# Two matrix products of a non-local block: plain fp32 in place of three fp32r passes

### What does this kernel compute?

```python
# g_x = g_w @ x + g_b          (128 x 1600), then averaged over windows of time:
phi   = psp(conv1x1(x, g_w, g_b))        # 1, 4, 8 and 16 windows x 25 = 725 columns
theta = conv1x1(x, theta_w, theta_b)     # 128 x 1600, transposed to 1600 x 128
f = einsum('bnc,bcs->bns', theta, phi)   # scores, 1600 x 725
f = softmax(f, axis=-2)                  # over the 1600 positions
y = einsum('bns,bsc->bnc', f, phi^T)     # the "second product"
y = softmax(y, axis=-2)                  # over the 1600 positions again
z = conv1x1(y, W_w, W_b) + x             # then batch norm and relu
```

### What was edited?

`y_group` multiplies `gT_scaled` by `probs` directly and `make_g` multiplies the weights by the window sums directly, both in fp32. The casts into high halves (ScalarE, one per image on VectorE) and the subtractions into low halves (GpSimd and VectorE) of these operands go, with the slots that held them; y and W of the output product keep their halves, y in buffers of its own. The factor 1/4 of the pooled projection moves into the activation that adds the bias. ScalarE waits at the start for the two biases alone; the batch-norm parameters and W are waited for by VectorE, in `bn_variance`, at its old place. The scaling of gT now waits for the last group of the image before.

```diff
@@ y_group
                 if c == 0:
-                    pe.wait_ge(gT_parts_ready, GC * b + q + 1)
-                wait_hi(pe, b, g)
-                pe.wait_ge(group_lo_ready_dve if g in dve_groups(b) else group_lo_ready, lo_count(b, g))
+                    wait_probs(pe, b, q)
+                    pe.wait_ge(gT_scaled_ready, GC * b + q + 1)
                 dst = y_chunk_ps(b, c)
-                for i in range(GT):
-                    t = GT * q + i
-                    hi, lo = gT_hi[0:SR, t * P:(t + 1) * P], gT_lo[0:SR, t * P:(t + 1) * P]
-                    p_hi, p_lo = slot(b, g, 0)[:, i], slot(b, g, 1)[:, i]
-                    nc.tensor.matmul(dst, hi, p_hi, start=(t == 0), stop=False)
-                    nc.tensor.matmul(dst, lo, p_hi, start=False, stop=False)
-                    mm = nc.tensor.matmul(dst, hi, p_lo, start=False, stop=(t == ST - 1))
+                for t in lot_tiles(q):
+                    mm = nc.tensor.matmul(dst, gT_scaled[0:SR, t * P:(t + 1) * P], probs[0:SR, b % 2, t, chunk(c)],
+                                          start=(t == 0), stop=(t == ST - 1))
@@ make_g
-                dst = g_ps[:, 0, 0:FINE]
                 for h in range(CH):
-                    x_hi, x_lo = probs_hi[:, Q_SLOT, h, 0:FINE], probs_lo[:, Q_SLOT, h, 0:FINE]
-                    nc.tensor.matmul(dst, gw_hi[:, h, :], x_hi, start=(h == 0), stop=False)
-                    nc.tensor.matmul(dst, gw_lo[:, h, :], x_hi, start=False, stop=False)
-                    mm = nc.tensor.matmul(dst, gw_hi[:, h, :], x_lo, start=False, stop=(h == CH - 1))
+                    mm = nc.tensor.matmul(g_ps[:, 0, 0:FINE], gw_sb[:, h, :], quad_sums[:, h, :],
+                                          start=(h == 0), stop=(h == CH - 1))
@@ scalar, opening
-                first_quad_hi()
-                act.wait_ge(weights_landed, 16 * WEIGHT_DMAS)
+                act.wait_ge(biases_landed, 16 * BIAS_DMAS)
@@ vector
-            def scale_gT_hi(b, lot):
+            def scale_gT(b, lot):
                 dve.wait_ge(gT_saved, b + 1)
                 dve.wait_ge(zinv_ready, GC * b + lot + 1)
+                if b > 0:
+                    dve.wait_ge(group_used, GROUPS * b)
                 for t in lot_tiles(lot):
                     cols = slice(t * P, (t + 1) * P)
-                    last = nc.vector.tensor_scalar(gT_hi[0:SR, cols], gT[0:SR, b % 2, cols],
+                    last = nc.vector.tensor_scalar(gT_scaled[0:SR, cols], gT[0:SR, b % 2, cols],
                                                    zinv[0:SR, t:t + 1], None, ALU.mult)
-            def scale_gT_lo(b, lot):
...
@@ vector, phase(p)
                 pair_upper(p + 1)
-                group_lo(p - 1, 7)
                 maxima(p, 2)
-                group_lo(p - 1, 10)
...
-                quad_lo(p + 1)
...
-                scale_gT_hi(p, 0)
-                first_group_hi(p)
-                scale_gT_hi(p, 1)
+                scale_gT(p, 0)
+                scale_gT(p, 1)
...
-                scale_gT_lo(p, 2)
                 residual(p - 1, 3)
-                group_lo(p, 4)
```

More of the change, by code:

```diff
@@ L40, in psp_nonlocal_kernel @@
     GROUPS = NC * GC
[L41 to L45, removed]
     BY_CHUNKS = (0, 3)
     BANK = 512
-    assert CW <= BANK and N == NC * CW and ST == GC * GT and GROUPS % SLOTS == 0
+    assert CW <= BANK and N == NC * CW and ST == GC * GT
     level_at, at = {}, 0
@@ L93, in psp_nonlocal_kernel @@
         gT = sb("gT", [P, 2, ST * P])
-        gT_hi = sb("gT_hi", [P, ST * P], F32R)
-        gT_lo = sb("gT_lo", [P, ST * P], F32R)
+        gT_scaled = sb("gT_scaled", [P, ST * P])
         probs = sb("probs", [P, 2, ST, N])
-        probs_hi = sb("probs_hi", [P, SLOTS, GT, CW], F32R)
-        probs_lo = sb("probs_lo", [P, SLOTS, GT, CW], F32R)
         neg_max = sb("neg_max", [P, ST])
@@ L113, in psp_nonlocal_kernel @@
         yzinv = sb("yzinv", [P, 1])
-        gw_hi = sb("gw_hi", [P, CH, C2], F32R)
-        gw_lo = sb("gw_lo", [P, CH, C2], F32R)
-        gw_landing = y_sb[:, 0:CH * C2].rearrange("p (h o) -> p h o", h=CH)
+        y_hi_sb = sb("y_hi_sb", [P, 2, 2, CW], F32R)
+        y_lo_sb = sb("y_lo_sb", [P, 2, 2, CW], F32R)
+        gw_sb = sb("gw_sb", [P, CH, C2])
         tw_sb = sb("tw_sb", [P, CH, C2])
@@ L159, in psp_nonlocal_kernel @@
         second_fine_lo_ready = sem("second_fine_lo_ready")
+        biases_landed = sem("biases_landed")
         weights_landed = sem("weights_landed")
@@ L191, in psp_nonlocal_kernel @@
         zinv_ready = sem("zinv_ready")
[L192 to L197, removed]
+        gT_scaled_ready = sem("gT_scaled_ready")
         group_used = sem("group_used")
@@ L237, in pair_sums_of_phi @@
                     (sums[:, REST:FINE // 2], phi[:, 0:SR], phi[:, SR:2 * SR]))
[L240 to L243, removed]
+        WEIGHT_DMAS = 2
+        BIAS_DMAS = 2
         LANDED = 2 * 16
@@ L292, in groups_through @@
             return GROUPS * b + (LAST_ORDER if b == LAST else IN_ORDER).index((c, GC - 1)) + 1
[L294 to L308, removed]
         def lot_tiles(lot):
@@ L318, in wait_probs @@
                 engine.wait_ge(derived_probs_ready, 2 * (b + 1))
[L320 to L348, removed]
         block = ctx.enter_context(nc.Block())
@@ L466, in save_phi_lo @@
                                         ALU.subtract).then_inc(phi_lo_ready, 1)
[L468 to L474, removed]
             def end_of_first():
@@ L478, in end_of_first @@
                 coarse_phi(1)
-                group_lo(0, 0)
                 pair_lower(2, 0)
                 save_phi_lo(1)
-                group_lo(0, 1)
-                group_lo(0, 2)
                 pair_lower(2, 1)
-                group_lo(0, 3)
-                group_lo(0, 4)
-                group_lo(0, 5)
             def phase(p):
-                group_lo(p - 1, 6)
-                group_lo(p - 1, 7)
-                group_lo(p - 1, 8)
-                group_lo(p - 1, 9)
                 quads(p + 1)
-                group_lo(p - 1, 10)
-                group_lo(p - 1, 11)
                 coarse_phi(p + 1)
-                group_lo(p, 0)
                 save_phi_lo(p + 1)
-                group_lo(p, 1)
                 pair_lower(p + 2, 0)
-                group_lo(p, 2)
-                group_lo(p, 3)
-                group_lo(p, 4)
-                group_lo(p, 5)
                 pair_lower(p + 2, 1)
[L509 to L528, removed]
             pool.wait_ge(bn_step, 1)
@@ L551, in _ @@
                 phase(p)
-            closing()
         @block.tensor
@@ L560, in make_g @@
                 if b == 0:
-                    pe.wait_ge(first_lo_step, 2)
-                else:
-                    pe.wait_ge(quads_hi_ready, b)
-                    pe.wait_ge(quads_lo_ready, b)
-                dst = g_ps[:, 0, 0:FINE]
+                    pe.wait_ge(first_quads_step, 2)
+                    pe.wait_ge(g_w_landed, 16)
+                else:
+                    pe.wait_ge(quads_ready, b)
                 for h in range(CH):
-                    x_hi, x_lo = probs_hi[:, Q_SLOT, h, 0:FINE], probs_lo[:, Q_SLOT, h, 0:FINE]
-                    nc.tensor.matmul(dst, gw_hi[:, h, :], x_hi, start=(h == 0), stop=False)
-                    nc.tensor.matmul(dst, gw_lo[:, h, :], x_hi, start=False, stop=False)
-                    mm = nc.tensor.matmul(dst, gw_hi[:, h, :], x_lo, start=False, stop=(h == CH - 1))
+                    mm = nc.tensor.matmul(g_ps[:, 0, 0:FINE], gw_sb[:, h, :], quad_sums[:, h, :],
+                                          start=(h == 0), stop=(h == CH - 1))
                 mm.then_inc(g_ready, 1)
@@ L680, in make_out @@
                     dst = out_ps(b, k)[:, c, 0:CW]
-                    y_hi, y_lo = probs_hi[:, Y_SLOT[pair], c], probs_lo[:, Y_SLOT[pair], c]
+                    y_hi, y_lo = y_hi_sb[:, pair, c], y_lo_sb[:, pair, c]
                     nc.tensor.matmul(dst, hi, y_hi, start=(b < LAST), stop=False)
@@ L705, in opening @@
                 make_theta(0, 0)
-                pe.wait_ge(consts_ready, 1)
                 make_g(0)
@@ L845, in _ @@
             act.dma_start(tw_sb[:], theta_wT.rearrange("(h p) o -> p h o", p=P)).then_inc(theta_w_landed, 16)
-            act.dma_start(gw_landing, g_wT.rearrange("(h p) o -> p h o", p=P)).then_inc(g_w_landed, 16)
-            act.dma_start(gb_sb[:], g_b.rearrange("(p o) -> p o", o=1)).then_inc(weights_landed, 16)
-            act.dma_start(tb_sb[:], theta_b.rearrange("(p o) -> p o", o=1)).then_inc(weights_landed, 16)
+            act.dma_start(gw_sb[:], g_wT.rearrange("(h p) o -> p h o", p=P)).then_inc(g_w_landed, 16)
+            act.dma_start(gb_sb[:], g_b.rearrange("(p o) -> p o", o=1)).then_inc(biases_landed, 16)
+            act.dma_start(tb_sb[:], theta_b.rearrange("(p o) -> p o", o=1)).then_inc(biases_landed, 16)
             act.dma_start(bn[:], bn_params).then_inc(weights_landed, 16)
```

(157 more changed lines are left out.)

5 lines of the change are left out of this document (removed).

### What did one profiled run look like?

One profiled execution on the slowest core, in us unless ns is written; L12 is line 12 of the kernel. 1 busy time (PEld: TensorE's weight loads), 2 busy tenths in 40 slices (PEclk: granted clock), 3 DMA queues, 4 the chain that ended last, 5 costly groups with the idle time before them and its releaser, 6 DMA issues.

```text
span 383.0 us, 4570 instructions; the slowest of 8 cores (378.0 to 383.0 us)
## 1 busy us (share of the span) xinstructions
PE 321.2 (84%) x1488; PEld 281.2 (73%) x1488; DVE 342.7 (89%) x534; ACT 256.1 (67%) x409; POOL 199.2 (52%) x153
## 2 busy tenths in 40 slices
PE   1868689996899798997798789996898798786796
PEld 0457479865888588976798588875898597786675
DVE  1689998999999989999999999999999989979961
ACT  1328947297675858596775958577675958684744
POOL 1240547438492756736493666627493665905300
PEclk9989968999999998998999998999999989988999
DMA  7930000000550032400441033400520011100314
GB/s 189 321 130 2 2 0 0 2 0 3 171 164 9 1 118 96 130 0 0 173 137 37 1 116 98 130 0 0 174 86 2 1 77 51 44 0 0 131 43 171
DMA packets 10646, 26.90 MB, mean 70 GB/s; under 512 B 1536, under 2 KB 2688, under 8 KB 10624
## 3 DMA queue, kind: packets, MB, share of 16 engines
q1 hardware_dynamic: 9504, 26.22, 20.5%
q10 hardware_dynamic: 1120, 0.40, 0.5%
HBM read 13.51 MB, written 13.11 MB: 69 GB/s over the span
## 4 chain that ended last, share of the span: by engine, by line
DVE 58%; PE 26%; issue 7%; ACT 3%; DMA 3%; ACTq 1%; DVEq 0%
DVE half_max L1126 11%; DVE probs_lo L1250 9%; DVE gT_lo L1226 7%; DVE gT_hi L1218 5%; PE f_ps L629 4%; DMA Ww_sb<-in_W_wT 3%; DVE theta_lo L1100 3%; PE f_ps L631 3%; PE f_ps L630 3%; DVE derived_max L1150 3%; DVE probs L1123 3%; DVE pair_sums L1260 3%; ACT probs L918 3%; DVE probs L1131 2%; DVE probs_lo L1194 2%
## 5 line engine op out<-in xcount | busy, mean ns | idle before, releaser
L473 POOL TENSOR_TENSOR probs_lo<-probs,probs_hi 121x800 fp32r<-121x800 f32 x67 | 138.7, 2083 | 74.7 <-ACT probs_hi L945 74.5
L918 ACT ACTIVATE probs<-f_ps,neg_max 121x800 f32<-121x800 f32 x72 | 66.1, 925 | 63.0 <-DVE neg_max L1139 63.0
L945 ACT CAST probs_hi<-probs 121x800 fp32r<-121x800 f32 x86 | 70.9, 859 | 4.3 <-PE pair_b L661 4.1
L629 PE MATMUL f_ps<-theta_hi,phi_hi 128*121 128x400 f32 x144 | 54.6, 379 | 20.4 <-ACT probs L918 14.8
L659 PE MATMUL pair_b<-probs_hi,gT_hi 121*128 121x400 f32 x168 | 60.0, 357 | 3.8 <-DVE probs_lo L1250 2.1
L660 PE MATMUL pair_b<-probs_hi,gT_lo 121*128 121x400 f32 x168 | 59.2, 353 | 0.0
L1126 DVE TENSOR_REDUCE half_max<-f_ps 121x1 f32<-121x800 f32 x56 | 54.0, 984 | 5.8 <-PE f_ps L631 4.9
L661 PE MATMUL pair_b<-probs_lo,gT_hi 121*128 121x400 f32 x168 | 59.0, 351 | 0.0
L630 PE MATMUL f_ps<-theta_lo,phi_hi 128*121 128x400 f32 x144 | 52.8, 366 | 0.0
L631 PE MATMUL f_ps<-theta_hi,phi_lo 128*121 128x400 f32 x144 | 52.7, 366 | 0.0
L629 PEld LDWEIGHTS f_ps<-theta_hi,phi_hi 128*121 128x121 f32 x144 | 27.9, 194 | 28.1 <-ACT probs L918 19.6
(11 more groups left out here) (151 smaller groups left out, 655.8 us busy)
## 6 DMA issues: line engine op xcount, KB each, us to landing
x_ring<-in_x SPq DMA_DIRECT2D x32, 400.0 KB, 4.7
out<-x_ring SPq DMA_DIRECT2D x30, 400.0 KB, 2.5
out<-x_ring SPq DMA_DIRECT2D x4, 200.0 KB, 1.9
tw_sb<-in_theta_wT ACTq DMA_DIRECT2D x1, 128.0 KB, 6.4
y_sb<-in_g_wT ACTq DMA_DIRECT2D x1, 128.0 KB, 8.5
Ww_sb<-in_W_wT ACTq DMA_DIRECT2D x1, 128.0 KB, 12.8
gb_sb<-in_g_b ACTq DMA_DIRECT2D x1, 0.5 KB, 8.1
tb_sb<-in_theta_b ACTq DMA_DIRECT2D x1, 0.5 KB, 9.2
```

The lines of the kernel that those rows point to most:

```text
L473: nc.gpsimd.tensor_tensor(slot(b, g, 1), group_of(b, g), slot(b, g, 0).bitcast(F32), ALU.subtract).then_inc(group_lo_ready, 1)
L629: nc.tensor.matmul(dst, hi, theta_hi[:, chunk(c)], start=True, stop=False)
L918: nc.scalar.activation(probs[0:SR, b % 2, t, chunk(2 * half, 2)].rearrange("p (c n) -> p c n", c=2), score_units(b, t)[half][0:SR, :, 0:CW ...
L945: nc.scalar.copy(slot(b, g, 0), group_of(b, g)).then_inc(group_hi_ready, 1)
```

### How long did it take before?

| | busy us | share of span |
|---|---|---|
| TensorE matmul (PE) | 321.2 | 84% |
| VectorE (DVE) | 342.7 | 89% |
| ScalarE (ACT) | 256.1 | 67% |
| GpSimd (POOL) | 199.2 | 52% |

### What did the forecast say?

TensorE was to bound the kernel instead of VectorE: 387 us less 15 over six middle images and 6.5 at the first image, the last breaking even, gave 365.5; predicted 365 us, range 354 to 380.

### Did it help?

Run time went down by 10.9%.

The changed kernel takes 344.5 us (343.66 to 345.29) beside 387.2 us before: a ratio of 0.891, interval 0.8885 to 0.8935, some 42.7 us less. The profiled executions give 341.6 us of span after and 383.0 us before. The forecast was 365 us, in a range from 354 to 380.

The account below looks back on a forecast made before the run.

Parts of the forecast that it names:

- The limit moves from VectorE to TensorE: Per image, VectorE loses some 12.5 us, leaving 28; TensorE rises to about 40.9 us busy and runs almost without gaps.
- The waits before the output product: TensorE's 1.99 us wait before the output product, with VectorE still busy on gT_lo, should go.
- Plain fp32 costs 0.12 us more per product, 25 us in all: On TensorE, 26 triples per image become plain fp32 at 0.67 instead of 0.55 us: 3.2 us per image.
- A middle image at 41 us: Each of six middle images takes 41 us instead of 43.5, with little TensorE idle time; 15 us saved.
- The last images break even: Last image: products dearer by 3 us, waits shorter by as much, so roughly no change.
- The first image 6.5 us shorter: First image: four gT_lo and one low half leave the chain, about 5.5 us, plus perhaps 1 us of the start.
- The feared case: Scores, maximum, exponential still gate each tile; TensorE keeps 5.3 us idle and lower-clock stretches: 405 us; slower given 0.08.
- The rival that the extra hops cast, subtraction, matmul had held the kernel: Follow-up forecast, all splitting put back unwaited-for: hops ahead of each group, not load, held the kernel; 344 to 350 us.

### Why was the prediction right in its direction and 20 us too cautious?

**The main cause.** The gain comes from the splitting work that left VectorE and GpSimd, not from the matmuls, which got dearer. With the removed casts and subtractions put back as work that nobody waits for, beside the same plain fp32 matmuls, the kernel took 398 us instead of 344.5; with VectorE's and GpSimd's alone also 398; with ScalarE's alone 342.7. VectorE's share alone cost 13 us (357), ScalarE's and GpSimd's together 22.5 (367). The excess of the pair, some 17 us, comes from VectorE's instructions running longer beside GpSimd's: a low half of gT took 1.37 us on average with all of this work, 0.54 with VectorE's share alone. The net gain of 42.7 us is what is left of a larger one: a kernel with three fp32r passes in the second product and none of the removed splitting, which leaves the low halves out, took 322.2 us. So the splitting had cost some 64 us, its load and the hops through the other engines together, and 22 of them pay for the dearer matmuls.

**Where this comes from.** The trace of the kernel before has both cases within one image. VectorE (start, duration, engine, line, instruction, count):

```profile
85.11 2.86 DVE L1226 SCALAR_TENSOR_TENSOR gT_lo<-gT,zinv,gT_hi 121x128 fp32r<-121x128 f32 x2
...
100.12 0.61 DVE L1226 SCALAR_TENSOR_TENSOR gT_lo<-gT,zinv,gT_hi 121x128 fp32r<-121x128 f32 x2
101.55 0.98 DVE L1250 TENSOR_TENSOR probs_lo<-probs,probs_hi 121x800 fp32r<-121x800 f32 x1
...
108.39 2.71 DVE L1250 TENSOR_TENSOR probs_lo<-probs,probs_hi 121x800 fp32r<-121x800 f32 x1
```

GpSimd in the same stretch, with its idle time before an instruction:

```profile
85.89 1.93 POOL L473 TENSOR_TENSOR probs_lo<-probs,probs_hi 121x800 fp32r<-121x800 f32 x1
87.77 1.53 POOL L465 TENSOR_TENSOR phi_lo<-phi,phi_hi 128x605 fp32r<-128x605 f32 x1
...
103.00 1.92 POOL L473 TENSOR_TENSOR probs_lo<-probs,probs_hi 121x800 fp32r<-121x800 f32 x1 [5.28 <-ACT probs_hi L945]
...
105.68 7.22 POOL L473 TENSOR_TENSOR probs_lo<-probs,probs_hi 121x800 fp32r<-121x800 f32 x3
```

Two low halves of gT took 2.86 us beside GpSimd and 0.61 while it waited; a low half of probabilities took 0.98 us while it waited and 2.71 beside it. In the traces only instructions of VectorE that work from SBUF to SBUF are slowed by GpSimd. Scaling gT took 0.67 us on average with all the splitting put back against 0.32 with VectorE's share alone, and one pair 2.76 against 0.47 in the changed kernel. That the kernel before wrote the scaled gT in fp32r is not the reason: the kernel with three passes and no splitting does so too, and its scaling took 0.33. A maximum over PSUM is not slowed (0.98 us with GpSimd at work and without), and neither is one over SBUF (1.81 us with and without). The Trainium skill, in "SBUF — State Buffer", section "Who interferes with whom", says that VectorE and GpSimd share a pair of SBUF ports that one instruction holds to its end, that a scaling with one SBUF input can take it in a fast mode, that an instruction with two SBUF inputs contends with a reading GpSimd instruction, and that a reduction never does. The traces agree in all three kinds, with the numbers above.

**The limit moves from VectorE to TensorE: right.** TensorE went from 84% to 95% busy, VectorE from 89% to 66%, and 86% of the chain that ended last is TensorE's. The waits before the output product, which the forecast saw go, went: six of up to 2.0 us before, none of that kind after. The forecast left VectorE 28 us per image, and 27.5 were measured. It took the prices of VectorE's subtractions as the trace had them, GpSimd's share in them included, and did not ask why they were so dear.

**Plain fp32 costs 0.12 us more per product, 25 us in all: right.** The same kernel with three fp32r passes per product of the second product and no low halves took 322.2 us, 22.4 less. The Trainium skill, in "FP8 and Floating Point Precision", section "TensorE Precision Notes", says that true fp32 is four passes through the array. An estimate from that, 4 x 400 columns at 2.4 GHz, is 0.667 us; the trace shows 0.672.

**A middle image at 41 us: too long, the first step that failed.** It took 38.87. The prediction added 3.2 us to the 37.66 us for which TensorE had been busy per image. But busy time holds more than work: a record of an fp32r pass is 0.34 us long at steps of 0.18, so each gap adds the run-out of the last pass to the busy time, and the clock stood at 0.96 in that stretch. The floor had to be made from start-to-start steps at full clock: 84 fp32r passes at 0.183 us (scores and output), 34 plain fp32 products at 0.672 (8 of theta, 24 of the second product, 2 of the projection) and 0.66 us of transposes are 38.9 us, which is what each middle image measures. The same count for the kernel before, with 162 passes and 8 plain products, is 35.7 us, 2.0 less than its busy time. So the forecast saved 2.5 us per middle image where 4.4 were measured (43.3 to 38.9), which over the five images of the middle stretch is 9.5 of the 20 us.

**The clock is the smaller part of that.** Before, a middle image with the clock at 1.00 throughout took 42.61 us with TensorE busy for 37.06, 1.4 us more than its steps; the stretch that the forecast read, with the clock at 0.96, has 37.66. The next image, at 0.92, took 43.63 with 39.52.
**The last images break even: wrong, the second step that failed.** From the last pooled projection to the end the kernel took 86.20 us before and 73.83 after. With the 2.5 us of a middle image that may lie in this stretch, the forecast is 9.9 us short here, the other half of its miss. It had put the shorter waits at 3 us, as much as the products get dearer. But the stretch had 16.25 us in which TensorE did nothing (86.20 - 69.95) and kept 3.98, of which 3.2 stand after its last product in both. The trace before has the waits one by one, among them those on low halves of gT for 2.6, 2.4 and 1.6 us and of probabilities for 2.1. TensorE's busy time stayed (69.95 to 69.85) although the products are dearer; the clock rose from 0.94 to 1.00 there, and the run-outs of the gaps went. How much each of these two gave is not shown.

**The first image 6.5 us shorter: right in size.** The start, up to the pooled projection of image 2, measured 7.0 less (80.42 to 73.40). Waiting for the biases apart is the smaller part: the first theta product's low half starts at 16.0 us instead of 17.5, still behind VectorE's own wait for the last weights. That part was read from the traces and not run apart.

**The feared case, that scores, maximum and exponential gate each tile and TensorE keeps its gaps: not so.** TensorE waited for exponentials 14.8 us in the largest group before and 1.0 us in all after, and with its work cut to 35.9 us per image, by three passes without splitting, it still had no gap. The rival that the extra hops cast, subtraction, matmul had held the kernel is not needed to explain the gain, since the splitting put back as dead work brought no hop back and took all of the gain. What the hops alone would cost was not run.

### What carries over to other kernels?

When the limit moves to another engine, take its new floor from start-to-start steps at full clock and not from its busy time, which holds the run-outs of gaps that will close. Work that GpSimd does in the SBUF is not free for VectorE: a SBUF-to-SBUF instruction beside it can take twice its time or more, so load moved to GpSimd may come back on VectorE. And a split that makes a product cheaper on TensorE (three passes 0.55 us, plain fp32 0.67) must be weighed with the casts and subtractions that feed it, which cost some 64 us here (53 put back as dead work) against 22.

### What did the runs show that was not expected?

ScalarE took 254.1 and 253.4 us of busy time in the runs with its dead casts and without VectorE's dead work, against 182.0 without casts. The casts cost nothing, though they stand in order between the exponentials: 342.7 us with them alone, and 398 with and 397.7 without them beside the dead work of VectorE and GpSimd. VectorE's dead work cost 13 us with the engine at 35.9 of 41.0 us; by the waits, what counted was which instructions it stood ahead of. And beside GpSimd even a tiny instruction can stand for long. The sum of two numbers per partition that the softmax needs takes 0.15 us as a rule; with ScalarE's and GpSimd's dead work, on the slowest core, one of the 24 took 8.15 us, in a stretch in which GpSimd made 13 subtractions in a row. That is as long as four of these subtractions:

```profile
314.40 8.15 DVE L1112 TENSOR_TENSOR zsum<-zhalf 121x2 f32<-121x2 f32 x1
```

```profile
298.41 24.12 POOL L422 TENSOR_TENSOR dead_pool<-dead_a,dead_b 121x800 fp32r<-121x800 f32 x13
```

On the other seven cores of that execution the longest took 0.8 us; in the kernel before, 1.8.
